# A graph network kernel: the first 75 gathers take raw rows of x from the start, and are projected afterwards

## The chip, the cores and the metric

The kernel runs on one core of a Trainium2 chip. The metric is device time in microseconds (us), from one launch to its end; the median of several runs is compared.

## The reference, cut to what matters

12500 nodes with 96 features (`x`), 400000 edges sorted by destination (`src`, `dst`). Two layers of message passing, each followed by a layer norm. The change touches layer 0:

```
node_feat = _mlp(x, W_node, b_node, g_node, beta_node)
edge_feat = _mlp(edge_attr, W_edge, b_edge, g_edge, beta_edge)
message = jnp.concatenate([x[src], x[dst], edge_feat], axis=1)
message = _mlp(message, W_msg, b_msg, g_msg, beta_msg)
agg = jax.ops.segment_sum(message, dst, num_segments=12500)
x = _layernorm(x + agg + node_feat)
```

where `_mlp(h, W, b, gamma, beta)` is `relu(h @ W + b)`, normalised over all rows. The concatenation is never built: `x[src] @ W_msg[0:96]` is the row `src` of the table `x @ W_msg[0:96]`, and that row is what is gathered for an edge. Layer 1 gathers in the same way from a table made of the rows that layer 0 gives.

## The kernel before, in words

**Tiles.** The edges stand in G = 125 groups of 3200. A group has STEPS = 5 steps of ST = 5 tiles of 128 edges, so 25 tiles (TG), and one tile is gathered by one indirect DMA of GpSimd: 128 rows of 96 floats (48 KB), by the indices in a column of `idx`. The nodes stand in NCH = 20 chunks of 125 partitions x 5 rows x 96.

**The stages, in order of time.**

1. `project(0)`: SP loads a chunk of x into `xs`, TensorE transposes it (line 651), ScalarE copies it to `xT`, TensorE projects it with `W_msg[0:96]` (line 667), ScalarE copies the result to `u_st`, and SP stores it to `source_rows` in DRAM (line 380). Two buffers each way.
2. SP issues the loads of the parameters and, in one transfer, of all of `dst` (line 401, into a part of `onehot`). ScalarE casts the first destinations and `dst` (lines 1046 and 1047), VectorE makes relative destinations, and then TensorE starts `project(1)`.
3. `project(1)`: the chunks of x are loaded again, by ScalarE's queue, and projected with two further matrices. ScalarE's queue stores `dest_rows` (352 KB a chunk), and the node sums are taken.
4. The statistics of `edge_feat`: 125 groups, for which nothing is gathered.
5. The edge loop of layer 0 (`layer0_group`): per step, one-hot matrices, the edge part, the rows of `dest_rows` by a window, the gathered rows, relu, and the sums by destination on TensorE (line 765).
6. A middle part: layer norm, the tables for layer 1. Then the edge loop of layer 1, and an end part over the chunks.

**GpSimd** runs beside all of this. After its constants (done at 3.5 us) it waits until both halves of `source_rows` are stored (`u_out`), and then goes over the groups: wait for `idx` of a step, 5 gathers into `grows` (line 629).

**The queue.** In layer 0 the gathers are ahead of their use, so SP moves each finished step of `grows` on to `gathered_queue` in DRAM (`enqueue`, line 415), and when that store has landed it loads the indices of the same step of the next group (`load_indices`, line 406). ScalarE takes the steps out again with `dequeue` (line 1108, into `pre`), three steps ahead of their use in the edge loop. In groups 0 to 19 SP also issues, behind each group, a load of a chunk of x to `x_all` (line 431) and two transfers of zeros to `sums` (line 434); VectorE waits for all of `x_all` before its edge loop.

In layer 1 there is no queue: TensorE reads `grows` directly.

The code that the diff touches, and what calls it, with the line numbers of the profile:

## Time and profile before

| | |
|---|---|
| median of 3 runs | 8495.26 us (8476.35 to 8498.5) |
| the profiled execution, its own time | 8513.02 us |
| its span, first to last instruction | 8511.3 us |
| mean granted clock of TensorE | 0.892 of full |
| busy: PE, PEld | 7019.3 us, 6687.1 us |
| busy: DVE, ACT, POOL | 3534.0 us, 3331.1 us, 6041.2 us |
| indirect DMAs on POOL | 6250, mean 966 ns |

PE is TensorE's matmuls and PEld its weight loads (they overlap), DVE is VectorE, ACT ScalarE, POOL GpSimd, SP SyncE. SPq and ACTq are the DMA issues of SP and ScalarE. A busy share is a mean over stages that have different limits, so none of these numbers names the bound alone. The profiled execution is one execution; its time stands beside its span, since the durations below are from it.

### The profile page before, as it was taken

Reading aid. Unit: us, or ns where it says so; the run is one execution under the profiler, and the core shown is the slowest. Engines: PE = TensorE matmul, PEld = TensorE weight load, DVE = VectorE, ACT = ScalarE, POOL = GpSimd, SP = SyncE. Lnnn points to the kernel's source line nnn. Section 1 sums busy time; section 2 is a strip of 40 time slices with the busy share of each in tenths; the row PEclk is TensorE's granted clock in tenths of the full one; section 3 lists DMA queues with packets and bytes.
Section 4 is the critical chain, followed back from the end, with each engine's and each line's share of the span. In section 5 each row is a group of like instructions: output and inputs, shape, how many; then the busy total and the mean of one; then the engine's idle time right before and its main releaser. Section 6 shows DMA issues by size and latency. Waiting matters only on the chain.

```text
span 8511.3 us, 193724 instructions
## 1 busy us (share of the span) xinstructions
PE 7019.3 (82%) x67398; PEld 6687.1 (79%) x67398; DVE 3534.0 (42%) x7738; ACT 3331.1 (39%) x5408; POOL 6041.2 (71%) x6268
## 2 busy tenths in 40 slices
PE   6777799999987878777758888888888888888886
PEld 6566699999987777777658888888788888888886
DVE  2799966666653333333432222222222222222223
ACT  3677766666653443434332222222222222222223
POOL 4777777777777777777317777777777777777771
PEclk9999999999987777777659999999999999989997
DMA  4443355555544444444323333333333333333332
GB/s 138 126 111 101 87 145 149 149 148 150 149 135 122 121 120 119 120 120 121 94 83 82 84 83 83 83 83 83 83 83 83 83 83 83 83 82 84 83 83 84
DMA packets 801578, 890.42 MB, mean 105 GB/s; under 512 B 394030, under 2 KB 696542, under 8 KB 801542
## 3 DMA queue, kind: packets, MB, share of 16 engines
q1 hardware_dynamic: 433140, 388.34, 15.7%
q0 software_dynamic: 200000, 307.60, 15.2%
q10 hardware_dynamic: 168402, 194.03, 8.0%
q8 instruction: 20, 0.33, 0.0%
q14 instruction: 16, 0.13, 0.0%
HBM read 679.86 MB, written 209.45 MB: 104 GB/s over the span
## 4 chain that ended last, share of the span: by engine, by line
POOL 62%; issue 25%; DMA 9%; PE 1%; ACT 1%; SPq 1%; DVE 1%; POOLq 1%; ACTq 0%; DVEq 0%
POOL grows L629 62%; DMA grows<-source_rows,idx 3%; DMA idx<-in_src 2%; DMA dest_rows<-v_st 2%; DMA y_ch<-h_rows 1%; DMA gathered_queue<-grows 1%; DMA xs<-in_x 1%; SPq L415 0%; POOLq L620 0%; ACT xs L1196 0%; PE ps L667 0%; PE ps L651 0%; ACT u_st L1196 0%; DVE r L1315 0%; POOLq L627 0%
## 5 line engine op out<-in xcount | busy, mean ns | idle before, releaser
L629 POOL DMA_INDIRECT grows<-source_rows,idx x6250 | 6038.6, 966 | 2301.3 <-issue 1959.2
L765 PE MATMUL ps<-hm,onehot 128*128 128x97 f32 (+1 forms) x12500 | 1784.5, 294 | 319.4 <-ACT hm L1135 319.3
L765 PEld LDWEIGHTS ps<-hm,onehot 128*128 128x128 f32 x12500 | 1646.6, 208 | 344.4 <-ACT hm L1135 344.0
L875 PE MATMUL ps<-onehotT,win 128*96 128x128 bf16 x9375 | 1142.0, 236 | 663.7 <-DMA grows<-source_rows,idx 615.0
L875 PEld LDWEIGHTS ps<-onehotT,win 128*96 128x96 bf16 x9375 | 970.9, 136 | 734.4 <-issue 428.3
L1502 DVE TENSOR_TENSOR hm<-ps,pre 128x480 f32<-128x480 f32 x625 | 411.3, 658 | 2550.6 <-PE ps L885 2537.9
L877 PE MATMUL ps<-ident,grows 128*96 128x128 f32 x6250 | 1425.8, 314 | 0.0
L1095 ACT COPY onehotT<-ps 128x640 bf16<-128x640 bf16 x1252 | 859.2, 686 | 1290.9 <-PE ps L757 1262.4
L1436 DVE TENSOR_TENSOR onehot<-ps,rel 128x640 f32<-128x640 f32 x1254 | 1030.2, 822 | 312.9 <-PE ps L765 308.8
L1218 ACT ACTIVATE heT<-ps 96x640 f32<-96x640 f32 x625 | 437.5, 700 | 1806.6 <-PE ps L877 1790.0
L1065 ACT ACTIVATE heT<-ps,cols 96x640 f32<-96x640 f32 x1251 | 963.2, 790 | 189.0 <-DVE ea L1383 165.7
L1135 ACT ACTIVATE hm<-pre 128x480 f32<-128x480 f32 x625 | 377.3, 604 | 1419.6 <-issue 980.1
L783 PE MATMUL ps<-wc,heT 97*128 97x96 f32 x6250 | 912.9, 298 | 0.0
L877 PEld LDWEIGHTS ps<-ident,grows 128*96 128x96 f32 x6250 | 878.9, 184 | 0.0
L725 PE MATMUL ps<-eaT,we_blk 108*96 108x128 bf16 (+1 forms) x6255 | 784.6, 277 | 95.6 <-ACT heT L1065 94.3
L783 PEld LDWEIGHTS ps<-wc,heT 97*128 97x128 f32 x6250 | 834.2, 210 | 9.6
L885 PE MATMUL ps<-wm,heT 97*128 97x96 f32 x6250 | 833.9, 283 | 0.0
L885 PEld LDWEIGHTS ps<-wm,heT 97*128 97x128 f32 x6250 | 801.8, 203 | 0.0
L725 PEld LDWEIGHTS ps<-eaT,we_blk 108*96 108x96 bf16 (+1 forms) x6255 | 603.9, 163 | 205.7 <-ACT heT L1065 143.4
L1485 DVE TENSOR_TENSOR pre<-ps,pre 128x480 f32<-128x480 f32 x625 | 407.9, 653 | 685.5 <-PE ps L787 682.9
L757 PE MATMUL ps<-ident_b,onehot 128*128 128x128 bf16 x6260 | 596.1, 230 | 72.8 <-ACT eaT L1062 42.1
L1474 DVE TENSOR_TENSOR acc_sq<-acc_sq,pre 128x480 f32<-128x480 f32 x625 | 408.9, 654 | 534.3 <-ACT pre L1140 531.8
(163 smaller groups left out, 5671.0 us busy)
## 6 DMA issues: line engine op xcount, KB each, us to landing
gathered_queue<-grows SPq DMA_DIRECT2D x625, 240.0 KB
pre<-gathered_queue ACTq DMA_DIRECT2D x625, 240.0 KB
pre<-in_edge_attr SPq DMA_DIRECT2D x625, 240.0 KB
grows<-source_rows,idx POOLq DMA_INDIRECT x6250
idx<-in_src SPq DMA_DIRECT2D x1250, 2.5 KB
eas<-in_edge_attr ACTq DMA_DIRECT2D x251, 50.0 KB
source_rows<-u_st SPq DMA_DIRECT2D x40, 234.4 KB
win_ld<-dest_rows ACTq DMA_DIRECT2D x126, 72.0 KB
```

The source lines that it names most:

```text
L629: pool.indirect_dma_start(out=grows[:, j, t * C:(t + 1) * C], out_offset=None, in_=srows[k], in_offset=bass.IndirectOffsetOnAxis(ap=idx[:, ...
L725: last = nc.tensor.matmul(in_bank(bank, t), we_blk[0:rows_, r, :], eaT[0:rows_, b, q * P:(q + 1) * P], start=True, stop=True)
L757: last = nc.tensor.transpose(flat_b[:, at:at + P], high[:, t * P:(t + 1) * P], ident_b[:, :])
L765: last = nc.tensor.matmul(ps[:, 6, 0:WIDTH[k]], onehot[:, j, t * P:(t + 1) * P], hm[:, j, t, 0:WIDTH[k]], start=False, stop=(j == STEPS - ...
L783: nc.tensor.matmul(ps[:, 2 + j % 2, t * C:(t + 1) * C], heT[:, j, t * P:(t + 1) * P], wc1[:, :], start=(t == 0), stop=False)
L875: nc.tensor.matmul(o, win[:, m * C:(m + 1) * C], onehotT[:, j, t * P:(t + 1) * P], start=(m == 0), stop=False)
L877: last = nc.tensor.matmul(o, grows[:, j, t * C:(t + 1) * C], ident[:, :], start=False, stop=True)
L885: last = nc.tensor.matmul(ps[:, 7, t * C:(t + 1) * C], heT[:, j, t * P:(t + 1) * P], wm2[:, :], start=True, stop=True)
L1065: return nc.scalar.activation(heT[0:C, j, :], flat[0:C, bank * BANK:bank * BANK + ST * P], ACT.Relu, bias=cols[:, BE:BE + 1])
L1095: nc.scalar.copy(onehotT[:, j, :], flat_b[:, 2 * bank * BANK:2 * bank * BANK + ST * P]).then_inc(s.T_copied, 1)
L1218: nc.scalar.activation(heT[0:C, j, :], flat[0:C, at:at + ST * P], ACT.Relu).then_inc(s.H_relu, 1)
L1436: nc.vector.tensor_tensor(onehot[:, j, :].rearrange("p (t w) -> p t w", w=P), iota_ps.unsqueeze(1).to_broadcast([P, ST, P]), rel[:, bass.d ...
```

## The change

- GpSimd gathers groups 0 to 2 (EARLY = 3, 75 tiles) as raw rows of x, into `x_all`, from the beginning on. Their indices come by a load of their own, `idx_first`. It waits for `wa_in` at 32, which counts `idx_first` and the first weights. The loop over groups in layer 0 then runs from 3 to 124.
- After `project(0)`, TensorE transposes and projects the 75 tiles in 15 steps of 5; ScalarE copies them, writes the result over the raw rows in `x_all`, and sends it to `gathered_queue` by its own DMA queue.
- ScalarE waits for these 15 stores before its first `dequeue`, and SP before each load to `x_all`.
- The loads to `x_all` and the zeros of `sums` are issued in groups 8 to 27 (FILL = 8) instead of 0 to 19.
- `x_all`, `xT` and `u_st` have 128 partitions or columns where they had 125. The semaphores `turn`, `a_turn`, `norm_turn` become one, `zero_w` goes into `param_in`, and counts are moved by the 15 steps (`chunks_before`).

The diff, cut to its core:

```diff
+    EARLY = 3
+    FILL = 8
+    NE = EARLY * STEPS
...
-        x_all = sb("x_all", [NP, NT * C])
+        x_all = sb("x_all", [P, NT * C])
...
-        xT = [sb(f"xT{b}", [C1, CH * NP]) for b in range(2)]
+        xT = [sb(f"xT{b}", [C1, CH * P]) for b in range(2)]
...
+        idx_first = sb("idx_first", [P, EARLY, TG], I32)
...
         @block.sync
         def _(sp):
+            for j in range(STEPS):
+                sp.sem_inc(stored[j], 16 * EARLY)
+            sp.dma_start(idx_first[:, :, :], src_v[0:EARLY, :, :].rearrange("g p t -> p g t")).then_inc(wa_in, 16)
             for b in range(2):
                 load_x(sp, b, b)
             sp.dma_start(*PARAMS[0]).then_inc(wa_in, 16)
...
             for j in range(STEPS):
-                sp.dma_start(idx[:, j, :], src_v[0:1, :, j * ST:(j + 1) * ST].rearrange("a p t -> (a p) t"))\
+                sp.dma_start(idx[:, j, :], src_v[EARLY:EARLY + 1, :, j * ST:(j + 1) * ST].rearrange("a p t -> (a p) t"))\
                   .then_inc(idx_in[j], 16)
...
             def enqueue(i, j, more):
 
-                sp.wait_ge(gathered[j], 16 * ST * (i + 1))
+                sp.wait_ge(gathered[j], 16 * ST * (1 - EARLY) + 16 * ST * i)
...
-            with sp.Fori(0, NCH) as i:
+            with sp.Fori(EARLY, FILL) as i:
                 queue_group(i)
-
-                sp.dma_start(x_all[:, bass.ds(i * CHC, CHC)], x_v[:, bass.ds(i * CHC, CHC)]).then_inc(xall_in, 16)
+            with sp.Fori(FILL, FILL + NCH) as i:
+                queue_group(i)
+
+                sp.wait_ge(first_out, 16 * NE)
+                c = i - FILL
+                sp.dma_start(x_all[0:NP, bass.ds(c * CHC, CHC)], x_v[:, bass.ds(c * CHC, CHC)]).then_inc(xall_in, 16)
                 for k in range(2):
                     n = CH * WIDTH[k]
-                    sp.dma_start(sums_v[k][:, bass.ds(i * n, n)], zeros[0:NP, 0:n]).then_inc(L[k].sums_out, 16)
+                    sp.dma_start(sums_v[k][:, bass.ds(c * n, n)], zeros[0:NP, 0:n]).then_inc(L[k].sums_out, 16)
...
-            with sp.Fori(NCH, G - 1) as i:
+            with sp.Fori(FILL + NCH, G - 1) as i:
                 queue_group(i)
...
+            pool.wait_ge(wa_in, 32)
+            for g in range(EARLY):
+                for j in range(STEPS):
+                    for t in range(ST):
+                        tile = g * TG + j * ST + t
+                        pool.indirect_dma_start(
+                            out=x_all[:, tile * C:(tile + 1) * C], out_offset=None, in_=x,
+                            in_offset=bass.IndirectOffsetOnAxis(ap=idx_first[:, g, j * ST + t:j * ST + t + 1], axis=0))\
+                          .then_inc(first_rows[g], 16)
             for k in range(2):
                 for b in range(2):
                     pool.wait_ge(u_out[b], 16 * (NCH // 2) * (k + 1))
-                with pool.Fori(0, G) as i:
-                    pool.wait_ge(idx_in[0], 16 * (k * G + 1) + 16 * i)
-                    pool.sem_inc(L[k].turn, 1)
+                LOADS = (1 - EARLY, G - EARLY + 1)[k]
+                with pool.Fori(EARLY * (1 - k), G) as i:
+                    pool.wait_ge(idx_in[0], 16 * LOADS + 16 * i)
+                    pool.sem_inc(turn, 1)
...
+            def transpose_first(e):
+                pe.wait_ge(first_rows[e // STEPS], 16 * TG)
+                pe.wait_ge(xT_ready, NCH + e)
+                for j in range(CH):
+                    tile = e * ST + j
+                    last = nc.tensor.transpose(in_bank(0, j, C, P), x_all[:, tile * C:(tile + 1) * C], ident[:, :])
+                last.then_inc(xs_T, 1)
+
+            def project_first(e):
+                pe.wait_ge(xT_ready, NCH + e + 1)
+                pe.wait_ge(u_ready, NCH + e - 1)
+                for j in range(CH):
+                    last = nc.tensor.matmul(ps[:, 2 + 3 * (e % 2), j * C:(j + 1) * C], xT[e % 2][0:C, j * P:(j + 1) * P],
+                                            proj_w[0][0:C, 0:C], start=True, stop=True)
+                last.then_inc(proj_done, 1)
+
             project(0)
+            for e in range(NE):
+                transpose_first(e)
+                if e:
+                    project_first(e - 1)
+            project_first(NE - 1)
             pe.wait_ge(base_cast, 1)
...
+            def copy_first_T(e):
+                act.wait_ge(xs_T, NCH + e + 1)
+                nc.scalar.copy(xT[e % 2][0:C, :], flat[0:C, 0:CH * P]).then_inc(xT_ready, 1)
+
+            def store_first(e):
+                act.wait_ge(proj_done, NCH + e + 1)
+                g, j = divmod(e, STEPS)
+                converted = x_all[:, e * STC:(e + 1) * STC]
+                nc.scalar.copy(converted, ps[:, 2 + 3 * (e % 2), 0:STC]).then_inc(u_ready, 1)
+                act.wait_ge(u_ready, NCH + e + 1)
+                act.dma_start(queue[g:g + 1, :, j * STC:(j + 1) * STC].rearrange("a p n -> (a p) n"), converted)\
+                   .then_inc(first_out, 16)
...
                 if r == 0:
+                    for e in range(NE):
+                        copy_first_T(e)
+                        if e:
+                            store_first(e - 1)
+                    store_first(NE - 1)
                     act.wait_ge(dst_in, 32)
...
             AHEAD = 3
+            act.wait_ge(first_out, 16 * NE)
             for j in range(AHEAD):
                 dequeue(0, j)
```

## Rows read from the trace of the kernel before

**Rows 1.** The page's chain that ended last, its shares by engine and by line.

```profile
POOL 62%; issue 25%; DMA 9%; PE 1%; ACT 1%; SPq 1%; DVE 1%; POOLq 1%; ACTq 0%; DVEq 0%
POOL grows L629 62%; DMA grows<-source_rows,idx 3%; DMA idx<-in_src 2%; DMA dest_rows<-v_st 2%; DMA y_ch<-h_rows 1%; DMA gathered_queue<-grows 1%; DMA xs<-in_x 1%; SPq L415 0%; POOLq L620 0%; ACT xs L1196 0%; PE ps L667 0%; PE ps L651 0%; ACT u_st L1196 0%; DVE r L1315 0%; POOLq L627 0%
```

**Rows 2.** By stage: length, busy (PE, PEld, DVE, ACT, POOL), clock, DMA share, rate.

```profile
0.00:90.00 90.00, 66.01 (x300) 61.20 (x300) 4.33 (x6) 26.01 (x41) 2.85 (x19) 1.00 0.32 110
...
116.00:266.00 150.00, 108.24 (x500) 103.18 (x500) 70.75 (x105) 53.89 (x96) 101.59 (x106) 1.00 0.50 163
...
300.00:1085.00 785.00, 607.88 (x4198) 468.18 (x4196) 721.50 (x1992) 585.43 (x863) 594.21 (x626) 1.00 0.37 102
1085.00:2430.00 1345.00, 1334.58 (x16653) 1306.10 (x16652) 873.49 (x1832) 908.95 (x1551) 1033.50 (x1022) 1.00 0.55 149
2430.00:4143.00 1713.00, 1362.72 (x12685) 1304.75 (x12684) 657.22 (x1325) 698.46 (x1184) 1308.21 (x1327) 0.76 0.44 121
...
4434.00:8344.00 3910.00, 3241.40 (x31430) 3170.19 (x31430) 984.58 (x1625) 869.83 (x1250) 2955.79 (x3125) 0.92 0.32 83
```

**Rows 3.** Timeline of GpSimd: start, duration, line, operation, idle before.

```profile
89.77 1.13 POOL L629 DMA_INDIRECT grows<-source_rows,idx  x1 [86.27 <-issue]
...
113.71 3.03 POOL L629 DMA_INDIRECT grows<-source_rows,idx  x1 [0.30 <-issue]
...
4141.77 0.94 POOL L629 DMA_INDIRECT grows<-source_rows,idx  x1 [0.30 <-issue]
...
4434.89 0.95 POOL L629 DMA_INDIRECT grows<-source_rows,idx  x1 [292.18 <-DMA idx<-in_src]
```

**Rows 4.** Groups by line of GpSimd, from 89 to 300 us.

```profile
L629 POOL DMA_INDIRECT grows<-source_rows,idx x152 | 147.6, 971 | 149.6 <-issue 130.8 <-DMA idx<-in_src 18.8
```

**Rows 5.** Waits, from 2430 to 4143 us: total, times, longest.

```profile
ACT hm L1135 <- DMA gathered_queue<-grows: 186.5, 74, 4.4
```

**Rows 6.** The chain in order of time: start, duration, what; up to 190 us.

```profile
1.59 5.50 DMA proj_w<-in_L_gnn_W_msg
...
72.35 6.23 DMA xs<-in_x
...
84.67 3.88 DMA source_rows<-u_st
...
162.77 5.88 DMA gathered_queue<-grows
171.16 17.95 DMA gathered_queue<-grows
```

**Rows 7.** DMA queues, time share: 10 to 84 us, then 116 to 266.

```profile
q1 hardware_dynamic: 4690, 8.66, 31.8%
...
q0 software_dynamic: 3405, 5.24, 13.7%
```

**Rows 8.** Timeline of SP's DMA issues, around 170 us.

```profile
169.34 0.31 SPq L431 DMA_DIRECT2D x_all<-in_x  x1
169.84 0.71 SPq L434 DMA_DIRECT2D sums<-zeros  x2
171.16 10.15 SPq L415 DMA_DIRECT2D gathered_queue<-grows  x3
```

**Rows 9.** Timeline of TensorE: two chunks of project(0), ends of project(1).

```profile
13.42 2.26 PE L667 MATMUL ps<-proj_w,xT 96*125 96x96 f32 x10
...
16.51 2.26 PE L667 MATMUL ps<-proj_w,xT 96*125 96x96 f32 x10
...
115.98 1.28 PE L651 MATMUL ps<-ident,xs 125*96 125x125 f32 x5 [5.10 <-DVE rel L1277]
...
256.90 8.56 PE L667 MATMUL ps<-proj_w,xT 97*125 97x96 f32 x40
```

**Rows 10.** Timeline of ScalarE: the first cast behind the load of `dst`.

```profile
109.40 0.30 ACT L1046 CAST base_f<-base_i 1x125 f32<-1x125 int32 x1 [24.76 <-DMA onehot<-in_dst]
```

**Rows 11.** Groups by line from 1085 to 2430 us: one instruction per step.

```profile
L1485 DVE TENSOR_TENSOR pre<-ps,pre 128x480 f32<-128x480 f32 x353 | 230.0, 652 | 332.7 <-PE ps L787 330.2 <-issue 2.5
```

More of the change, by code:

```diff
@@ L46, in build_gnn @@
     NR = N + P
+    EARLY = 3
+    FILL = 8
+    NE = EARLY * STEPS
+    assert CH == ST and EARLY * TG <= NT
     PARTS = 3
@@ L205, in build_gnn @@
             "ea_in", "ea_hi", "ea_rest", "ea_mid", "ea_split", "eaT_done", "eaT_sb"))
-        a_he, a_relu, a_bn, a_turn, a_mv = (sem(n) for n in ("a_he", "a_relu", "a_bn", "a_turn", "a_mv"))
+        a_he, a_relu, a_bn, turn, a_mv = (sem(n) for n in ("a_he", "a_relu", "a_bn", "turn", "a_mv"))
+        first_rows = [sem(f"first_rows{g}") for g in range(EARLY)]
         xn_scaled, xn_added, xn_done = (sem(n) for n in ("xn_scaled", "xn_added", "xn_done"))
@@ L252, in build_gnn @@
         f_T, f_mT, f_z, f_zr, f_zT, f_zT_sb, f_o, f_y = (sem("f_" + n) for n in ("T", "mT", "z", "zr", "zT", "zT_sb", "o", "y"))
-        norm_bnd, norm_turn, norm_agg, norm_eps, norm_root, norm_inv, norm_scaled, norm_done = (
-            sem("norm_" + n) for n in ("bnd", "turn", "agg", "eps", "root", "inv", "scaled", "done"))
+        norm_bnd, norm_agg, norm_eps, norm_root, norm_inv, norm_scaled, norm_done = (
+            sem("norm_" + n) for n in ("bnd", "agg", "eps", "root", "inv", "scaled", "done"))
         PARAMS = [(proj_w[0][0:C, 0:C], W_msg[0:C, :]), (proj_w[0][0:C, C:2 * C], W_msg[C:2 * C, :]),
@@ L640, in _ @@
             pe.wait_ge(const_ready, N_CONSTS)
-            pe.wait_ge(wa_in, 16)
+            pe.wait_ge(wa_in, 32)
             pe.wait_ge(bias_rows, 1)
```

62 lines of the change are left out of this document (31 added, 31 removed).

## The prediction

> **What bounds the kernel now.** I read the chain that ended last first [rows 1]. GpSimd's gathers of `source_rows` hold 62% of it, and "issue" 25%, which is mostly the gap between one gather and the next. So one instruction sets the time, 3125 times in each layer. Then the table by stage [rows 2], for the pace of that instruction in each stage and for what is idle beside it. In layer 1 (4434 to 8344) 3125 gathers take 3910 us, 1.251 us each: that is the floor of a gather. Layer 0's gathers begin at 89.8 us and the last one starts at 4141.8 [rows 3], 4052 us for 3125, where the floor would be 3906. The missing 146 us divide as follows:
>
> - 89.8 to 300: 152 gathers [rows 4] would need 190.0 us, so 20.2 us are lost. 18.8 us of it are waits for `idx`.
> - 300 to 1085: 626 gathers in 785 us, 2.5 us lost.
> - 1085 to 2430: 1022 in 1345 us, 1.316 us each, 67.5 us lost. PE is busy 1335 of 1345 us here: layer 0's edge loop works off the queue that had filled up.
> - 2430 to 4143: 1327 in 1713 us, 1.291 us each, 54 us lost. PE has caught up: it is idle for 350 us, and ScalarE waits 186.5 us for rows of the queue [rows 5].
>
> So layer 0 ends when its gathers end, and before 2430 PE and the gathers are decoupled by `gathered_queue`. What follows (the middle part, 292 us without a gather, then layer 1's gathers, then the end) hangs from the last gather of layer 0 without slack, so a shift of that gather moves the end by the same amount.
>
> **The change, part by part.** GpSimd does nothing between 3.5 and 89.8 us: it waits for `source_rows` to be complete. The change fills this gap with 75 gathers of raw rows.
>
> *Start and end of the early gathers.* They wait for `wa_in`, which now counts the first weights and `idx_first`. The weights landed at 7.1 us [rows 6] and stand behind one more DMA issue in SP's queue, so the first gather starts near 8.5. 75 gathers at 1.25 are 93.75 us: they end at 102.2. No row shows 75 gathers beside the x stage; the worst pace of a stretch is 210.2/152 = 1.383 us [rows 4], which gives 112.2.
>
> *The x stage beside them.* The loop over groups still waits for the last store of `source_rows`. That stage is paced by its transfers: a load takes 6.2 us with two in flight, and the DMA share stands at 0.32 [rows 2, 6]. Its queue's packets take 31.8% of the 16 engines' time, and the gathers in 116 to 266 took 13.7% for 106 gathers in 150 us [rows 7], which at 1.25 us each is 15.5%. If the mean share were the whole story, 0.32 and 0.155 leave half of the engines' time free, and the x stage ends as now, near 91. If the engines that carry it are full, it needs 1/(1 - 0.155) of its 74.5 us (10 to 84.5), 13.7 us more, and the loop may start at 104.5. I take the second, as the project(1) stage below is held up by transfers at a share of only 0.50. The Trainium skill says it more sharply (DMA: Bandwidth & Descriptors, "Why a DMA increments its semaphore by 16 and not by 1"): a transfer from SP or ACT is spread over the largest number of engines up to 16 that divides its rows. By that the 125 rows here would use 5 of 16 engines, whose share when full is 0.31, as the trace has it; the rule would give 104.5 and its absence 102.2. So the loop starts at 104.5, bounds 102.2 and 112.2, with 75 gathers done. In the kernel before, it starts at 89.8 with none done.
>
> *The losses in the front.* The waits for `idx` come from SP's queue: a store to `gathered_queue` took 5.9 us at 162.8, but 17.9 us at 171.2 [rows 6], right behind an `x_all` load and the zeroing of both `sums` [rows 8]. The indices of the next group are only loaded when that store has landed. The change moves these three transfers from groups 0 to 19 to groups 8 to 27. Group 8 comes up at 104.5 + 5 x 31.3 = 261 us, when project(1) is nearly over; from 300 on the same transfers cost next to nothing (2.5 us in all). Bounds for the loss up to 300: nothing, and the 20.2 us of before. I take 5, one wait when group 8 meets the last chunks.
>
> *ScalarE and TensorE.* 15 steps of 5 tiles (transpose, copy, project, copy, store) stand ahead of `base_cast` and of project(1). TensorE projects such chunks every 3.1 us when it waits for no load (13.42, 16.51 [rows 9]), so 15 take 47 us, starting when project(0) ends, near 99. They end near 147, where ScalarE released the same place at 109.4 [rows 10], held by the load of `dst`. That load is now behind a longer x stage, but still earlier than 147. Project(1) starts 38 us late: 154 instead of 116. But it took 149 us [rows 9] of which TensorE was busy 108 [rows 2], and waited for transfers; without `x_all` and `sums` beside it I take 120. So the statistics start about 10 us late (bounds: 5 early, 38 late), and so does the edge loop, at 1095. The 15 stores go by ScalarE's queue, 240 KB each, and nothing but the first `dequeue`, near 1090, waits for them. The `turn` semaphore, the padding of `xT` to 128 columns and the merged `param_in` cost nothing: each is off the gather's way, and if they were on it would be a few increments, under 1 us.
>
> **The sum.** At 1085 the kernel before had 778 gathers. The changed one has 75 + (1085 - 104.5 - 5 - 2.5)/1.25 = 853.4, which is 75.4 ahead. In the stage that sets the end, these are worth 1.291 us each: 97.3 us. Against it stands a longer catch-up. The edge loop consumes a group in 19.05 us (1345 us for 353 steps, which is 70.6 groups [rows 11]), and a group is gathered in 32.9, so the backlog shrinks by 0.0221 group per us. The backlog is 34.5 groups at 1095, and 1.4 remain when PE has caught up, as before: 1497 us, up to 2592. That is 152 us more at a pace of 1.316 instead of 1.291: 2.9 us. The 10 us at 1.25 instead of 1.316 give 0.5 back. Result: 97.3 - 2.9 + 0.5 = 95 us. The profiled execution took 8513.0 us, so this is 8418 in its terms. It is 17.8 us above the median of the runs, 8495.3: forecast 8400 us. PE keeps 350 us of idle time in the bound stage as cover; if that cover were gone, every us of its delay would count.
>
> **Rivals.** (A) *The early gathers and the x stage hinder each other.* If the gathers go at 1.383 us or the x stage is stretched past 112, and the `idx` waits stay, the start is 112 to 125 and the loss 10 to 20: 61 to 82 us are gained, 8413 to 8434. For it: the transfers of both share engines, and one gather beside the load of `dst` took 3.03 us [rows 3]. Against: most gathers of that stretch are at 1.25. (B) *A smoother front.* No loss up to 300 and a start at 102.2: 6.8 gathers more, 9 us, 8391 or a little less. (C) *The x stage gives it all back.* If its loads got every second turn only, it would take twice as long and end near 165: 60 us more than forecast, a gain of 35. To come within 0.3% it must end near 175. Against it: the gathers ask for 15.5% of an engine, not for half. (D) *Slower.* If layer 0 ended with TensorE and not with the gathers, the 38 us would be added: 8533. It decides from the point where PE loses more than the 350 us that it is idle from 2430 to 4143, and nothing here takes a tenth of that beyond the 38. (E) *The change doesn't do what it says:* the gathers start late because `idx_first` (384 short pieces) lands late. It would have to be 15 us late to cost 15.
>
> **How the numbers follow.** Forecast case 0.62 (8385 to 8415); A 0.20; B 0.09, with times down to 8378; C and E 0.06, partly within 0.3%; D 0.03. What this kernel's measurement can tell from no change is about 0.3%, 25 us; the three runs of before spread over 22. The range takes in the bounds: 8378 (B, less 12 us for the spread of the runs) to 8432 (A's end). Slower than 8521 is only D, 0.03; within 0.3% is part of C and E, 0.04; the rest, 0.93, is faster.
>
> **What would show it.** The first GpSimd gather near 8.5 us and the 76th near 105; x stage ending near 104 with its waits for `xs` longer; no wait for `idx` over 1 us before group 8; project(1) starting near 154 and shorter than 149 us; the statistics and the edge loop about 10 us late; the clock's fall from full near 2600 instead of 2430, when PE begins to wait; the last gather of layer 0 near 4047; layer 1 with 3910 us and all after it unchanged. I am wrong if the 76th gather is past 115, if the pace between 300 and 2600 differs from the rows of before, or if PE has no idle time before 4047.

## The result, and the profile after

| | median, us | runs | ratio to before, 95% interval |
|---|---|---|---|
| before | 8496.54 | 4, 8476.35 to 8498.5 | |
| changed | 8361.96 | 4, 8348.61 to 8370.77 | 0.9846, 0.9824 to 0.9867 |

The change gains 134.6 us, 1.54%. The forecast was a gain of 95 and a time of 8400 us, in a range of 8378 to 8432. The direction was right; the time is 38 us under the forecast and 16 us under the lower end of the range.

The profiled execution of the changed kernel took 8348.6 us, 13 us below its median, while that of the kernel before took 8513.0, 16 us above its own. So the two profiles lie 164.4 us apart where the medians lie 134.6 apart, and what is read from the pair has to be brought down by 30 us. Below, a second profile of each kernel helps with that.

The chain that ended last in the changed kernel is of the same make as [rows 1]:

```profile
POOL 64%; issue 26%; DMA 6%; PE 1%; ACT 1%; DVE 1%; SPq 1%; POOLq 1%; ACTq 0%; DVEq 0%
```

The table by stage of the changed kernel (stretch, length, then busy time of PE, PEld, DVE, ACT, POOL, granted clock, DMA share, GB/s); it answers to [rows 2]:

```profile
0.00:90.00 90.00, 61.24 (x277) 56.43 (x278) 4.36 (x6) 24.30 (x38) 63.38 (x83) 1.00 0.44 134
90.00:116.00 26.00, 25.13 (x121) 24.44 (x120) 0.00 (x0) 9.42 (x15) 19.61 (x21) 1.00 0.78 147
116.00:266.00 150.00, 120.77 (x562) 115.68 (x561) 65.62 (x95) 60.52 (x103) 114.63 (x117) 1.00 0.55 170
...
300.00:1085.00 785.00, 592.25 (x4091) 455.92 (x4092) 696.71 (x1918) 570.64 (x842) 593.87 (x628) 1.00 0.41 105
1085.00:2430.00 1345.00, 1325.01 (x16456) 1294.84 (x16456) 891.61 (x1898) 917.38 (x1555) 1021.92 (x1061) 1.00 0.57 151
2430.00:4043.00 1613.00, 1344.90 (x13341) 1292.92 (x13340) 711.14 (x1494) 740.90 (x1270) 1186.93 (x1210) 0.80 0.48 124
```

Here DMA share at 0 to 90 has risen from 0.32 to 0.44, and GpSimd works from 9.7 us on. The row that the forecast missed is that of 1085 to 2430: 1061 gathers, where the kernel before made 1022 in the same 1345 us. No part of the change puts work into this stage or takes any out of it. The gathers of that stretch as a group (count, busy us, mean ns, idle before), first of the changed kernel:

```profile
L653 POOL DMA_INDIRECT grows<-source_rows,idx x1061 | 1023.2, 964 | 323.4 <-issue 315.5 <-DMA idx<-in_src 7.9
```

and the same group of the kernel before:

```profile
L629 POOL DMA_INDIRECT grows<-source_rows,idx x1022 | 1034.0, 1012 | 311.7 <-issue 300.4 <-DMA idx<-in_src 11.3
```

The gap between two gathers is the same, 0.305 us. It is the gather itself that became shorter, 964 ns in the mean instead of 1012. The timeline of GpSimd in the changed kernel (start, duration, line, operation, idle before), which answers to [rows 3]:

```profile
9.73 1.12 POOL L636 DMA_INDIRECT x_all<-in_x,idx_first  x1 [6.24 <-DMA proj_w<-in_L_gnn_W_msg]
11.16 0.94 POOL L636 DMA_INDIRECT x_all<-in_x,idx_first  x1 [0.30 <-issue]
...
103.53 0.94 POOL L653 DMA_INDIRECT grows<-source_rows,idx  x1 [0.30 <-issue]
...
3984.50 0.95 POOL L653 DMA_INDIRECT grows<-source_rows,idx  x1 [0.30 <-issue]
4278.13 0.94 POOL L653 DMA_INDIRECT grows<-source_rows,idx  x1 [292.68 <-DMA idx<-in_src]
```

The 76th gather starts at 103.53; in the kernel before it started at 195.41, so 91.9 us are won in the front. The last gather of layer 0 starts at 3984.5 instead of 4141.8, 157.3 us earlier. What follows hangs from it as before: 293.6 us to the first gather of layer 1, and 3900 us for its 3125.

### The profile page after: what moved, and what is told of

Its sections match the earlier page's. It is cut to its first block, busy times and chain, and to the rows that moved or that the text cites. A ratio compares the mean times of both kernels' runs of the same rounds, so it can differ in the third digit from the quotient of the medians.

```text
span 8346.8 us, 194131 instructions
## 1 busy us (share of the span) xinstructions
PE 6901.9 (83%) x67623; PEld 6573.1 (79%) x67623; DVE 3535.0 (42%) x7738; ACT 3350.7 (40%) x5438; POOL 5975.3 (72%) x6268
## 4 chain that ended last, share of the span: by engine, by line
POOL 64%; issue 26%; DMA 6%; PE 1%; ACT 1%; DVE 1%; SPq 1%; POOLq 1%; ACTq 0%; DVEq 0%
POOL grows L653 63%; DMA grows<-source_rows,idx 2%; DMA dest_rows<-v_st 2%; DMA idx<-in_src 2%; POOL x_all L636 1%; DMA y_ch<-h_rows 1%; POOLq L644 0%; ACT xs L1259 0%; SPq L505 0%; PE ps L921 0%; SPq L425 0%; ACT u_st L1259 0%; PE ps L919 0%; PE ps L691 0%; PE ps L929 0%
## 5 line engine op out<-in xcount | busy, mean ns | idle before, releaser
L653 POOL DMA_INDIRECT grows<-source_rows,idx x6175 | 5901.7, 956 | 2174.5 <-issue 1861.7
L809 PE MATMUL ps<-hm,onehot 128*128 128x97 f32 (+1 forms) x12500 | 1727.7, 288 | 217.4 <-ACT hm L1198 217.2
L809 PEld LDWEIGHTS ps<-hm,onehot 128*128 128x128 f32 x12500 | 1593.5, 202 | 235.2 <-ACT hm L1198 235.1
L919 PEld LDWEIGHTS ps<-onehotT,win 128*96 128x96 bf16 x9375 | 953.3, 134 | 805.6 <-issue 331.2
L921 PE MATMUL ps<-ident,grows 128*96 128x128 f32 x6250 | 1407.5, 310 | 0.0
L827 PE MATMUL ps<-wc,heT 97*128 97x96 f32 x6250 | 891.8, 294 | 0.0
L827 PEld LDWEIGHTS ps<-wc,heT 97*128 97x128 f32 x6250 | 813.6, 206 | 9.4
L929 PE MATMUL ps<-wm,heT 97*128 97x96 f32 x6250 | 810.6, 278 | 0.0
L929 PEld LDWEIGHTS ps<-wm,heT 97*128 97x128 f32 x6250 | 779.4, 199 | 0.0
```

What stands on the lines that cost most here:

```text
L653: pool.indirect_dma_start(out=grows[:, j, t * C:(t + 1) * C], out_offset=None, in_=srows[k], in_offset=bass.IndirectOffsetOnAxis(ap=idx[:, ...
L809: last = nc.tensor.matmul(ps[:, 6, 0:WIDTH[k]], onehot[:, j, t * P:(t + 1) * P], hm[:, j, t, 0:WIDTH[k]], start=False, stop=(j == STEPS - ...
L827: nc.tensor.matmul(ps[:, 2 + j % 2, t * C:(t + 1) * C], heT[:, j, t * P:(t + 1) * P], wc1[:, :], start=(t == 0), stop=False)
L919: nc.tensor.matmul(o, win[:, m * C:(m + 1) * C], onehotT[:, j, t * P:(t + 1) * P], start=(m == 0), stop=False)
L921: last = nc.tensor.matmul(o, grows[:, j, t * C:(t + 1) * C], ident[:, :], start=False, stop=True)
L929: last = nc.tensor.matmul(ps[:, 7, t * C:(t + 1) * C], heT[:, j, t * P:(t + 1) * P], wm2[:, :], start=True, stop=True)
```

## The experiments

In the tables below, "loop" is the start of VectorE's first window copy of the edge loop, "caught up" the point from which a group takes as long as it is gathered, "pace" the time from one gather to the next, averaged over the stretch from loop to caught up. All are read from the one profiled execution of each kernel; the medians are of all its runs. One profiled execution can lie up to 24 us from its kernel's median (8516.7 against 8492.4 for the second profile of the kernel before), so a pace goes with a median only roughly.

**Repeats.** Both kernels again, on one chip.

> The kernel before, unchanged, for a second profile and for the spread. The gain was about 134 us by the medians and 164 between the two profiled executions, where 95 were forecast; what exceeds the forecast lies in layer 0 after 300 us, where the gathers lost 123 us over their floor in the kernel before and 69 in the changed one. Theory L (a VectorE instruction with two SBUF operands holds up the gather that falls on it, and the cost depends on how VectorE's steps lie against the gathers): in this execution the gathers of 1085 to 2430 may come out at a pace anywhere between 1.27 and 1.32 us. Theory D (something fixed in the kernel before slows the gathers): 1.316 again within 0.005, and 0.945 us again for an undisturbed gather.

> The changed kernel, unchanged, for a second profile and for the spread on the same chip as the others of this call. Expected 125 to 145 us faster than before by the medians. Theory L: the pace from 1105 to 2690 lies between 1.25 and 1.32 us and need not repeat the 1.272 of the first profile. Theory D: 1.272 again, and 0.942 us for an undisturbed gather against 0.947 in the kernel before.

**The running sum with one operand in SBUF.** In both kernels the addition `acc_sq<-acc_sq,pre` reads a PSUM tile in place of `acc_sq`, so the running sum is left out and the result of these two kernels is not that of the reference (the code is cut: `.rearrange(...)` splits the 480 columns into 5 x 96):

```
-  nc.vector.tensor_tensor(acc_sq[:, :], acc_sq[:, :], pre[:, j, :], ALU.add)
+  nc.vector.tensor_tensor(acc_sq[:, :].rearrange(...), iota_ps[:, 0:C].unsqueeze(1).to_broadcast([P, ST, C]),
+                          pre[:, j, :].rearrange(...), ALU.add)
```

> The kernel before, with one thing changed: the sum of squares of the messages in layer 0 adds a constant out of PSUM to the new squares, in place of the running sum in SBUF, so that VectorE's instruction has one SBUF operand and not two. The running sum is left out. Theory L: nearly all gathers over 1.0 us go away where only this instruction stood beside them, and the pace from 1085 to 4143 falls from 1.30 to 1.25 to 1.27: 60 to 115 us faster than before, about 8400. Theory D, or contention of transfers: the pace stays, 8490 to 8500.

> The changed kernel with the same single edit as the run before it: the sum of squares reads one SBUF operand, the running sum is left out. Theory L: 30 to 65 us faster than the changed kernel, about 8310, and the distance to the edited kernel before shrinks from 134 to the 92 to 98 us of the front alone. If the surplus over the forecast has another cause, the distance stays near 134.

| | median, us | runs' range | ratio to before | pace | loop | caught up | last gather of layer 0 |
|---|---|---|---|---|---|---|---|
| before again | 8492.43 | 8479.91 to 8516.67 | 0.9994 (0.9985 to 1.0004) | 1.320 | 1083 | 2397 | 4146.0 |
| changed again | 8364.77 | 8356.67 to 8374.96 | 0.9849 (0.9832 to 0.9865) | 1.278 | 1111 | 2673 | 4005.1 |
| before, one operand | 8389.85 | 8386.98 to 8393.55 | 0.9881 (0.9864 to 0.9897) | 1.256 | 1091 | 2510 | 4026.1 |
| changed, one operand | 8296.26 | 8290.04 to 8298.45 | 0.9767 (0.9751 to 0.9784) | 1.252 | 1113 | 2675 | 3935.5 |

The paces repeat, 1.316 and 1.320 in the kernel before and 1.273 and 1.278 in the changed one, so they belong to the program and not to the execution. The kernel before, run beside these, has a median of 8495.72. The edit takes 105.9 us off the kernel before and 68.5 off the changed one, and the pace falls to 1.25 in both: this addition makes gathers long, and it does so more often in the kernel before. Between the two edited kernels 93.6 us are left, and that is the front alone. The forecast had 97.3 for it, 75.4 gathers at 1.291 us; at the 1.25 of the edited kernels they are 94.3. So the gain between the unedited kernels, 130.9 us, is 93.6 of front and 37.3 of gathers that are no longer held up. The last stage, from caught up to the last gather, was slowed by the same addition: its pace of 1.292 and 1.289 in the two profiles of the kernel before falls to 1.250, and that of the changed kernel, 1.286 and 1.290, to 1.250. There the two kernels hardly differ, so the 37 us lie in the catch-up. The gathers of 1085 to 2430 us in the edited kernel before:

```profile
L629 POOL DMA_INDIRECT grows<-source_rows,idx x1072 | 1019.0, 951 | 326.8 <-issue 314.9 <-DMA idx<-in_src 11.9
```

**How a gather is held up.** GpSimd in the kernel before, around 1245 us:

```profile
1241.70 0.95 POOL L629 DMA_INDIRECT grows<-source_rows,idx  x1 [0.30 <-issue]
1242.95 1.30 POOL L629 DMA_INDIRECT grows<-source_rows,idx  x1 [0.30 <-issue]
1244.56 0.95 POOL L629 DMA_INDIRECT grows<-source_rows,idx  x1 [0.30 <-issue]
1245.82 1.32 POOL L629 DMA_INDIRECT grows<-source_rows,idx  x1 [0.30 <-issue]
...
1248.70 0.95 POOL L629 DMA_INDIRECT grows<-source_rows,idx  x1 [0.31 <-issue]
1249.95 0.95 POOL L629 DMA_INDIRECT grows<-source_rows,idx  x1 [0.30 <-issue]
...
1253.70 1.41 POOL L629 DMA_INDIRECT grows<-source_rows,idx  x1 [0.30 <-issue]
```

and the additions of VectorE in the same stretch:

```profile
1242.78 0.66 DVE L1474 TENSOR_TENSOR acc_sq<-acc_sq,pre 128x480 f32<-128x480 f32 x1 [0.66 <-ACT pre L1140]
...
1245.68 0.65 DVE L1474 TENSOR_TENSOR acc_sq<-acc_sq,pre 128x480 f32<-128x480 f32 x1
...
1249.16 0.65 DVE L1474 TENSOR_TENSOR acc_sq<-acc_sq,pre 128x480 f32<-128x480 f32 x1
...
1253.64 0.65 DVE L1474 TENSOR_TENSOR acc_sq<-acc_sq,pre 128x480 f32<-128x480 f32 x1
```

Each of the three long gathers starts while an addition is running. The first starts at 1242.95 and the addition ends at 1243.44, 0.49 us later: the gather is 0.36 longer than 0.94. For the second the overlap is 0.51 and the excess 0.38, for the third 0.59 and 0.47: the excess is the overlap less 0.12 or 0.13. The addition of 1249.16 begins 0.46 us after a gather's start and is over before the next one: it costs nothing. Counted from loop to caught up, each gather put down to the VectorE instruction that started last before it, if that one still runs (the durations are rounded to 0.01 us, so the sums are good to about 3 us):

| | gathers | that start while this addition runs | their excess over 0.945 us | excess of all | start while `onehot<-ps,rel` or `pre<-ps,pre` runs, and their excess |
|---|---|---|---|---|---|
| before | 1013 | 226 | 66.2 | 68.2 | 428, 0.7 |
| changed | 1262 | 139 | 28.8 | 26.3 | 539, -1.9 |
| changed again | 1222 | 147 | 34.1 | 32.6 | 563, -0.9 |

The two other operations are as long (0.82 and 0.65 us) and as frequent, but have one operand in PSUM, and cost nothing. So nearly all of the loss of this stage, 66.2 of 68.2 us in the kernel before, is this addition. Another VectorE addition with two SBUF operands does the same: in the edited kernel before, 30 gathers start while `ea<-ea_r,ea` (0.47 us) runs, and they hold 6.3 of the 6.5 us that are left of the excess, while 127 that start under the edited addition lose nothing.

The changed kernel has more steps in the stage and yet fewer that fall on a gather's start. This is not what evenly spread starts would give: the addition is the instruction started last for 15% of the stage in both kernels, but 22% of the gathers start under it in the kernel before (226 of 1013) and 11% in the changed one (139 of 1262). A group of the edge loop takes 18.8 to 19.1 us in all of these kernels, and 15 gathers at 1.2485 take 18.73: the two run nearly in step. From the first addition of one group to that of the next the changed kernel makes 15 gathers in 71 groups of 84 and 14 in the rest; the kernel before makes 15 in 30 groups of 69 and 14 in 39. The five additions of a group have places that recur: the third of a group runs across a gather's start in 61 groups of 69 in the kernel before and in 20 of 84 in the changed one, the first in 56 of 70 and in 84 of 85. Which places recur decides.

The Trainium skill (SBUF — State Buffer, "Who interferes with whom") says that a VectorE instruction with two inputs in SBUF contends with a GpSimd instruction that reads SBUF, as its second input comes over the interface that the two share. The gain from one operand in PSUM agrees. The same section infers that such a `tensor_tensor` does not hold back the making of descriptors; here indirect DMAs are held up by 0.36 to 0.47 us in the rows above, and the measurement decides.

**What sets the place?** The suspects of the change, one by one. First the transfers of `x_all` and `sums`, which the change moved from groups 0 to 19 to groups 8 to 27: the same move in the kernel before, and its undoing in the changed one.

```
before:   with sp.Fori(0, 8) as i:        queue_group(i)
          with sp.Fori(8, 8 + NCH) as i:  queue_group(i); the three transfers of chunk i - 8
changed:  FILL = 3                        (was 8)
```

> The kernel before, with only one part of the change: the loads of x_all and the zeroing of sums are issued in groups 8 to 27 instead of 0 to 19. Theory L with a pure matter of position: the waits for idx up to 300 us go (12 to 17 us faster), and the pace from 1085 to 2430 is whatever the positions give, 1.27 to 1.32. If this part alone sets the better pace, the pace is 1.27 and the kernel 45 to 60 us faster than before. If the pace belongs to the early gathers, 1.316 and 12 to 17 us faster.

> The changed kernel with that part undone: x_all and sums from group 3 on, right behind the early groups. The waits for idx come back in the front: 10 to 20 us slower than the changed kernel, if the pace of the edge loop stays 1.27. If moving those transfers is what gave the better pace, it is 45 to 60 us slower, near 8415.

Then the first position of VectorE against GpSimd, by one more instruction ahead of the loop, `link(nc.vector.memset(acc_sq[:, :], 0.0))`, in either kernel:

> The kernel before with one more memset on VectorE (about 0.5 us) ahead of the edge loop of layer 0, which moves the loop's steps by some half of a gather's distance against the gathers. If the place of the first step decides for the whole stage (a lock-in), the pace from 1085 to 2430 changes clearly from 1.316, by over 0.02. If the steps wander over all positions anyway and the pace is a mean over them, it stays within 0.01, and the time within 10 us of before.

> The changed kernel with the same memset. Lock-in: the pace from 1105 to 2690 moves away from 1.272 to 1.277, perhaps to 1.316, and the kernel is up to 40 us slower. No lock-in: the same as the changed kernel within 10 us.

| | median, us | runs' range | ratio to before (8497.2) | pace |
|---|---|---|---|---|
| before, transfers at 8 to 27 | 8492.24 | 8488.31 to 8507.75 | 0.9998 (0.9988 to 1.0007) | 1.311 |
| changed, transfers at 3 to 22 | 8381.31 | 8367.91 to 8384.56 | 0.986 (0.9843 to 0.9876) | 1.286 |
| before, shifted | 8500.35 | 8492.38 to 8517.86 | 1.0001 (0.9991 to 1.0011) | 1.312 |
| changed, shifted | 8368.32 | 8364.27 to 8375.47 | 0.985 (0.9833 to 0.9866) | 1.279 |

Neither carries the 37 us. The transfers cost the changed kernel 16.5 us when they stand early: until 300 us its gathers then wait 19.6 us for `idx`, where they waited 0.6 and 8.1 in the two profiles of the changed kernel, and the pace is 1.286 where it was 1.278. In the kernel before the wait sank too (6.9 us, where [rows 4] has 18.8), but of the 12 to 17 us expected the median shows 5, which its interval doesn't tell from nothing. The added memset moved the pace by less than 0.01 in either kernel: the places of the additions come back whatever the first one is.

Third, the code of the changed kernel without its early groups (`NE = 0`; all groups go through `source_rows`, while the merged loads, the moved transfers and the sizes of the tiles stay), and then with one:

```
e9:   NE = 0     SP, GpSimd, TensorE and ScalarE start from group 0
e10:  EARLY = 1  (was 3)
```

> The changed kernel without its early gathers and the 15 steps behind them: the tiles of 128 partitions, the merged semaphores, the load of idx_first and the later loads of x_all stay. Theory P (what sets how often the two-operand instruction falls on the start of a gather belongs to the early part: the lead of the gathers, or the code ahead of the loops): pace 1.31 to 1.32 from the start of the edge loop until TensorE has caught up, and 8480 to 8500 us. Theory Q (it belongs to the layout of the tiles and the semaphores): 1.27 to 1.28, and 8450 to 8465.

> The changed kernel with one early group instead of three. The front alone: 25 gathers instead of 75 are taken out of the wait, but the loop over groups still starts near 103, so by 76 gathers it is 62 us behind the changed kernel: 8427 if the pace of the edge loop stays at 1.275. If the surplus belongs to the three early groups (the lead of the gathers), the pace lies between 1.275 and 1.316 and the time near 8450 to 8465.

> A complete kernel, the changed one with two edits: the running sum of squares lies in PSUM, so that VectorE's addition reads one SBUF operand (384 and 96 columns in two instructions), and x_all and sums are issued in groups 12 to 31 instead of 8 to 27, clear of project(1). Theory L: as the run with one operand, 8296 us, less 5 to 10 us for the waits in the front: 8285 to 8300. If the second instruction on VectorE costs something, it is hidden, as VectorE has a third of its time free in the edge loop.

The last of these three texts is of a version of its own, which computes all that the changed kernel does: the first 384 of 480 columns of the running sum stay in PSUM, the other 96 are folded onto its first 96, and the transfers are moved to groups 12 to 31. Cut to the addition (the `.then_inc` calls, the zeroing ahead of the loop and the copy back to `acc_sq` behind it are left out):

```
+  acc_ps = ps[:, 1, P:P + 4 * C]
-  nc.vector.tensor_tensor(acc_sq[:, :], acc_sq[:, :], pre[:, j, :], ALU.add)
+  step(nc.vector.tensor_tensor(acc_ps, acc_ps, pre[:, j, 0:4 * C], ALU.add), most_added, n + 1)
+  nc.vector.tensor_tensor(acc_ps[:, 0:C], acc_ps[:, 0:C], pre[:, j, 4 * C:], ALU.add)
```

Then two and four early groups, and the kernel before with VectorE's loop 70 us later (112 of those memsets ahead of it), since the changed kernel starts its loop later too:

> The changed kernel with two early groups. By the front alone it is 31 us behind the changed kernel (25 gathers): 8396. If the pace of the edge loop follows the number of early groups, it lies between 1.275 and 1.314; if it flips, it is one of the two.

> The changed kernel with four early groups: the loop starts when 100 gathers are done, at 135, so the front is worth no more than with three, 8365. If the lead of the gathers made the pace, it should not be worse than 1.275, and TensorE catches up at about the same place, as the lead is the same.

> The kernel before with 112 memsets on VectorE (62 us) ahead of the edge loop: the loop starts 62 us later, which gives the gathers two more groups of lead, as in the changed kernel, with no other part of the change. Lead theory: the pace of the edge loop falls to 1.27 to 1.28, and the kernel is 30 to 40 us faster in spite of the delay. Otherwise: 1.31 to 1.32, and the same time as before within 10 us.

| early groups | median, us | runs' range | ratio to before | 76th gather | gain in the front | gain in the median | pace |
|---|---|---|---|---|---|---|---|
| 0 | 8495.74 | 8488.02 to 8509.7 | 0.9997 (0.9987 to 1.0006) | 197.0 | | | 1.317 |
| 1 | 8460.19 | 8458.98 to 8463.95 | 0.9952 (0.9937 to 0.9967) | 161.6 | 35.4 | 35.6 | 1.314 |
| 2 | 8400.35 | 8385.66 to 8415.05 (2 runs) | 0.9891 (0.9849 to 0.9933) | 129.3 | 67.7 | 95.4 | 1.302 |
| 3 (changed again) | 8364.77 | 8356.67 to 8374.96 | 0.9849 (0.9832 to 0.9865) | 103.8 | 93.2 | 131.0 | 1.278 |
| 4 | 8380.98 | 8373.87 to 8388.1 (2 runs) | 0.9868 (0.984 to 0.9897) | 104.2 | 92.8 | 114.8 | 1.285 |
| before, loop 70 us later | 8499.83 | 8485.21 to 8503.03 | 1.0004 (0.9992 to 1.0015) | 196.8 | | | 1.311 |

The gains are against the row with none. The rest of the change is worth nothing: it is all in the early groups. With one, the gain in the median is the gain in the front (35.6 against 35.4; that they agree so closely is chance, as each median is uncertain by some us). With three, 37.8 us come on top. With two and four it is 27.7 and 22.0, but these are medians of two runs each, and neither interval tells the surplus from nothing. A fourth group gives nothing back in the front: gather 101 starts at 135.4, and at 134.8 in the changed kernel, as the gathers of the fourth take the time in which others would run.

The places of the additions say more than these medians. In how many groups of the catch-up each addition of a group runs across a gather's start, out of the groups counted, and what the gathers held up by the third and the fourth lose in all. Here a gather counts under the whole of the addition, also in its last 0.08 us, in which the next instruction has begun and which cost nothing; so the changed kernel has 183 in this table and 139 in the one above.

| | groups | 1st | 2nd | 3rd | 4th | 5th | 3rd and 4th, us |
|---|---|---|---|---|---|---|---|
| before | 70 | 56 | 13 | 61 | 46 | 50 | 31.1 |
| before again | 69 | 56 | 11 | 64 | 52 | 52 | 33.9 |
| no early group | 72 | 55 | 12 | 68 | 60 | 51 | 35.9 |
| one | 73 | 60 | 8 | 70 | 53 | 58 | 32.4 |
| two | 78 | 54 | 11 | 76 | 56 | 52 | 28.7 |
| three (changed) | 85 | 84 | 28 | 20 | 18 | 33 | 8.4 |
| three (changed again) | 82 | 80 | 4 | 21 | 15 | 48 | 8.2 |
| four | 85 | 82 | 5 | 37 | 26 | 61 | 13.3 |

In the profile with two early groups the additions still have the places that they have in the kernel before. It is of the slower of that kernel's two runs, which lie 29 us apart (8415.05 and 8385.66), so whether the other run had them too is open. With three and four, the third and the fourth of a group have moved off the starts, and that is most of the surplus (31.1 to 8.4 and 33.9 to 8.2 us in the two pairs of profiles, in which the addition's whole cost falls by 37 and 36). That the loop starts late is not the cause: 70 us of delay in the kernel before neither cost nor gave anything, and PE made them up, as the forecast supposed.

The sum in PSUM took 8296.55 us (5 runs, 8286.05 to 8299.75), 0.976 (0.9747 to 0.9774) of the kernel before run beside it (8499.38): 203 us under it, and some 66 under the changed kernel. That is no less than the edited changed kernel (8296.26), so the move of the transfers to groups 12 to 31 did not bring the 5 to 10 us expected of it. Its gathers of 1085 to 2430 us:

```profile
L655 POOL DMA_INDIRECT grows<-source_rows,idx x1075 | 1018.5, 947 | 327.7 <-issue 314.6 <-DMA idx<-in_src 13.1
```

VectorE now spends 0.557 + 0.267 us where it spent 0.651, and its gathers of the catch-up went at 1.253 us.

**Where the code lies.** The last suspect is the place of the instructions in memory, which the change moved for every engine. The kernel before with increments of a semaphore that nobody waits for, executed once, on all three engines and then on one at a time:

```
e15:  all three of these
e16:  for _ in range(225): pe.sem_inc(norm_turn, 1)      TensorE, behind project(0)
e17:  for _ in range(100): act.sem_inc(a_turn, 1)        ScalarE, ahead of base_cast
e18:  for _ in range(225): pool.sem_inc(L[0].turn, 1)    GpSimd, ahead of its loop
```

> The kernel before with semaphore increments that nobody waits for (225 on TensorE, 100 on ScalarE, 225 on GpSimd) ahead of the loops, so that the code of the loops stands about as far back in each engine's program as in the changed kernel. If the place of the code sets the pace: 1.27 to 1.28 and 30 to 40 us faster. Otherwise 1.31 to 1.32 and the same time as before within 10 us.

> The kernel before with the 225 increments on TensorE alone, none on ScalarE and GpSimd. The run with all three came out at a pace of 1.297 in the edge loop (1.311 to 1.320 without them) and 16 us faster. If TensorE's code place is what did it: 1.29 to 1.30 here and 10 to 20 us faster; if not: 1.31 to 1.32 and no change.

> The kernel before with the 100 increments on ScalarE alone. If ScalarE's code place is what did it (ScalarE issues the transfers out of the queue and turns the squares over to VectorE, so it sets when the addition starts): 1.29 to 1.30 and 10 to 20 us faster. If not: 1.31 to 1.32 and no change.

> The kernel before with the 225 increments on GpSimd alone, where it waits for source_rows anyway. If the place of the gather loop's code is what did it: 1.29 to 1.30 and 10 to 20 us faster. If not: 1.31 to 1.32 and no change. If all three single ones give no change, the padded run's 16 us come from their sum or from chance.

| padded | median, us | ratio to before | pace | group, us |
|---|---|---|---|---|
| all three | 8482.44 (8474.99 to 8494.55) | 0.9983 (0.9972 to 0.9994) | 1.297 | 18.96 |
| TensorE | 8503.6 (8493.54 to 8511.07) | 1.0005 (0.9993 to 1.0016) | 1.310 | 19.04 |
| ScalarE | 8482.59 (8474.69 to 8494.99) | 0.9977 (0.9966 to 0.9989) | 1.308 | 18.96 |
| GpSimd | 8497.89 (8490.63 to 8509.96) | 1.0 (0.9989 to 1.0011) | 1.311 | 19.08 |

The kernel before, run beside them, has a median of 8498.95 for the first row and 8498.38 for the others. Padding ScalarE alone makes the kernel 16 us faster, as much as padding all three; the other two do nothing. The pace of ScalarE's row, 1.308, doesn't show it, and it comes from the slowest of that kernel's eight runs (8494.99); so it is not shown that these 16 us are gathers that are held up less. Each row's profile has the addition as the cause of the loss still; on ScalarE's row it costs 60.3 us from loop to caught up, where it cost 66.2 in the profile of before. So a part of the 37 us, by its size up to 16, might come from where ScalarE's code stands, or from the moment at which it goes on. These two were not told apart, nor was it tried whether removing such an effect from the changed kernel takes 16 us away again.

## Why the prediction was wrong

**The bound.** Right. Layer 0 ended with its gathers, and a gather won in the front was worth its time at the end: with one early group 35.4 us became 35.6, and with three, 91.2 us in the front (the 76th gather at 194.9 and 103.7) became 93.6 where the addition was edited.

**Start and end of the early gathers.** Forecast: the first at 8.5, the 76th at 104.5 to 105. Measured 9.73 and 103.53. The gathers went at 1.2507 us beside the x stage, not at the 1.383 of the upper bound, and they, not the x stage, were what ended last: the 76th, the first of the loop over groups, starts 0.30 us behind the end of the 75th like any other.

**The x stage beside them.** Two readings were weighed, no delay and 13.7 us. SP issues the transfers of the x stage in one queue, and its first parameter transfer is behind them. In the changed kernel it and the last store are

```profile
85.03 10.88 SPq L390 DMA_DIRECT2D source_rows<-u_st  x4
95.95 0.67 SPq L407 DMA_DIRECT2D proj_w<-zeros  x1
```

and in the kernel before they are

```profile
78.64 6.30 SPq L380 DMA_DIRECT2D source_rows<-u_st  x3
84.98 0.66 SPq L397 DMA_DIRECT2D proj_w<-zeros  x1
```

so the stage is 11.0 us longer. That is nearer to 13.7 than to none, although the mean share of the engines, 0.44, left half of their time free. The Trainium skill's rule (DMA: Bandwidth & Descriptors, "Why a DMA increments its semaphore by 16 and not by 1"), by which 125 rows use 5 of 16 engines, went with the 13.7, and the trace is nearer to it than to its absence. The start of the loop can't tell the two readings apart, as the 75th gather starts at 102.3 and ends at 103.2.

**The losses in the front.** Forecast 5 us until 300, where [rows 4] had 18.8 of waits. The profile shows 0.6 us of waits for `idx` from 103 to 300, the repeat 8.1:

```profile
L653 POOL DMA_INDIRECT grows<-source_rows,idx x154 | 149.9, 973 | 46.9 <-issue 46.3 <-DMA idx<-in_src 0.6
```

Right in its size, and that the transfers cost most where project(1) runs is borne out by the kernel that has them at group 3 again (19.6 us of waits). But the changed kernel does not owe its surplus to moving them, as the kernel before gained 5 us by it at most.

**ScalarE and TensorE.** The cast behind the 15 steps was forecast at 147, project(1) at 154, 120 us long, and the statistics 10 us late. Measured, against [rows 10] and [rows 9]:

```profile
144.37 0.30 ACT L1108 CAST base_f<-base_i 1x125 f32<-1x125 int32 x1 [0.42 <-ACT x_all L1078]
```

```profile
150.94 1.28 PE L675 MATMUL ps<-ident,xs 125*96 125x125 f32 x5 [5.10 <-DVE rel L1340]
...
274.97 8.56 PE L691 MATMUL ps<-proj_w,xT 97*125 97x96 f32 x40
```

Project(1) took 132.6 us and not 120, down from 149.5; the statistics came 17 us late instead of 10. The loop came 45 us late in the first pair of profiles (1125.5 against 1080.0), which is outside the bounds of the prediction (5 early, 38 late), 28 in the repeats and 23 in the edited pair. The slices of the page show when PE had caught up (the granted clock in tenths, 208.7 us each):

```profile
PEclk9999999999999877777569999999999999999997
```

The clock leaves its full level in the slice that begins at 2713, and in the kernel before in the one that begins at 2553. In stretches of 50 us the granted clock is 1.00 up to 2450 in both profiles of the kernel before, and up to 2750 and 2700 in those of the changed one, 300 and 250 us later where the forecast had 170 (2600 for 2430). The catch-up began later, with more groups in the queue. The delay cost nothing: PE is idle for 268 us from 2430 to 4043 (1345 of 1613), and ScalarE still waits for rows of the queue, as in [rows 5] (here from 2718 to 3985):

```profile
ACT hm L1198 <- DMA gathered_queue<-grows: 142.6, 57, 4.5
```

The kernel with a loop 70 us late is no slower.

**The sum, and the step that failed.** At 1085 the changed kernel had started 856 gathers, 848 in the repeat, against 853.4 forecast. The front's term, 97.3 us, measured 93.6 between the kernels without the two-operand addition. The step that failed is the one behind it: "That is 152 us more at a pace of 1.316 instead of 1.291: 2.9 us." It took the pace of the catch-up over from the kernel before as if it belonged to the stage, and let only the length of the stage change. In the changed kernel the pace was 1.273, and 1.278 in the repeat, and the term that stood as a loss of 2.9 is a gain: over the 1562 us of the repeat's catch-up, 1.316 would have given 1187 gathers and there were 1222, 35 more, at 1.29 us each 45 us. The two edited kernels put it at 37 by the medians. 97.3 less 2.9 plus 0.5 was 95; 93.6 and 37.3 are 131. The 37 us were not designed: nothing in the change aims at the places of the additions. That they moved so as to help is luck.

The pace above 1.25 was written down as "67.5 us lost" in the first part and never asked for its cause. The trace of the kernel before had the row: a gather of 1012 ns in the mean from 1085 to 2430, where [rows 3] has 0.94, beside the same gap. Had the 67.5 us been traced to the addition, the forecast would have had a term that can shrink or grow with the places of the additions, and, by an estimate, a range down to about 8330 (8400 less 67.5). The sentence "I am wrong if [...] the pace between 300 and 2600 differs from the rows of before" named the right place.

**The rivals.** None came. A (hindrance) did not, since the gathers were not slowed; B (smoother front) nearly came in its start (103.5 for 102.2) and its waits, but its gain, 9 us in the text and 7.5 by its own terms (7.3 us of front are 5.8 gathers at 1.291), is not the one that was found; C and E did not; for D, PE had its idle time. The cause that decided was in none of them.

**What stays open.** Shown: that a gather that starts under this addition is held up, how much, and that the changed kernel loses 37 us less to it. Not settled: why fewer of its additions run across the start of a gather. It is not the moved transfers, the first position or the later loop, each tried alone in the kernel before, nor the layout of the tiles and the semaphores, which without early groups gave the pace of before (1.317). The new places stand in the profiles with three and four early groups and not in those with none, one or two. Increments on ScalarE made the kernel before 16 us faster with no early group, by a way that is not shown. The rest is not explained; where 0.03 us at the start of an addition decide over 0.48 us of a gather, and two rhythms are 18.73 and 19.0 us long, it may be anything that moves one of them a little.

## What to carry to other kernels

When a rate carries the sum, as 1.316 us did here, find what makes it differ from the floor before you carry it to a changed kernel: compare the mean duration of one instruction with the shortest ones, and see what runs on the neighbouring engine when it is long. In a kernel that is bound by GpSimd's indirect DMAs, a VectorE addition with both operands in SBUF can be a cost of the gathers even when VectorE itself has time to spare (here it was busy 873 of 1345 us); with one operand in PSUM it cost the gathers nothing here, and that was worth 66 us more on top of the change. A head start in a queue was worth its time one for one here, as all that follows hangs from the last gather, but a fourth group of it gave nothing, as with three the gathers run without a gap from the start already.

## What the runs showed of the hardware

- An indirect gather of 128 rows of 384 bytes takes 0.94 us and the next begins 0.305 us later. The undisturbed pitch differed from one execution to the next, between 1.2485 and 1.251, and went with no kernel (both repeats had 1.2495). Over 6250 gathers that is up to 16 us; the first two profiles have 1.2509 and 1.2487, which is 14 of the 30 us by which they lie too far apart.
- A gather that starts while VectorE adds two SBUF operands ends later by the rest of that addition less 0.13 us, at most by 0.49 us (both kernels, first profiles and repeats). One that starts first is not held up, by any addition that begins up to 0.9 us behind it.
- The edge is sharp. In the same four profiles, all 55 gathers that start less than 0.03 us behind the start of the addition take their 0.94 us; of 64 between 0.03 and 0.05 us, 45 are held up; all 242 between 0.05 and 0.12 us are, by the whole rest of the addition less 0.13 us.
- 100 semaphore increments on ScalarE, executed once, changed a median of 8498 us by -16 us; 225 on TensorE or on GpSimd alone changed nothing that the intervals show (+5 and 0).
